# A first layer whose late chunks are cut another way, with two x blocks moved between DMA queues and a centring in two pieces, in a recommendation tower on eight cores

## The chip, the cores and the metric

The kernel runs on the eight cores of one Trainium2 chip, with 256 of the 2048 rows of the input on each. No core sends anything to another. The metric is the device time of the slowest core, in microseconds. On each core TensorE (PE) multiplies, ScalarE (ACT) and VectorE (DVE) prepare operands and finish results, GpSimd (POOL) computes a few small vectors and issues some DMAs, and SyncE (SP) issues all the others. SP's DMAs run on the hardware queue (q1), POOL's on the software queue (q0); both use the same 16 DMA engines.

## What is computed

```python
linear_out = x @ linear_w + linear_b
deep_out = silu(silu(x @ deep1_w + deep1_b) @ deep2_w + deep2_b)
cross_out = (x * (x @ cross_w.T) + cross_b) @ proj_w + proj_b
combined = concatenate([linear_out, deep_out, cross_out], axis=-1)
combined = (combined - bn_mean) * rsqrt(bn_var + 1e-3) * bn_gamma + bn_beta
out = silu(combined @ out_w + out_b)
out = (out - mean(out)) * rsqrt(var(out) + 1e-6) * ln_gamma + ln_beta   # over a row
```

All is float32; x is 2048x1024, the five layer weights are 1024x1024, out_w is 3072x1024.

## The kernel before, in words

**Splitting.** Every operand is split into a high part in float32r (ACT copies it) and a low part, the rest (DVE subtracts). A product is high times high and low of the activations in one matmul of 512 columns (`hi_step`), plus low times high in one of 256 (`lo_step`). One pair of 128x128 weight block and x block takes one `hi_step` and one `lo_step`.

**Layers and chunks.** The weights arrive as 64 chunks of 512 KB, in order: deep1, cross, deep2, proj, linear (8 each), then the output layer's 24. `w_raw` and `w_split` hold 6 chunks each, so chunk c takes the place of chunk c - 6. From the second layer on, chunk t holds the eight blocks k of one output tile t, and PE runs eight high steps (L368) and eight low steps (L372) for it. The last stage (`z_step`, L385 to L390) computes out in banks.

**First layer.** Its chunks 0 to 7 are cut otherwise, since x arrives at the same time: x has eight blocks k of 128 features (`X_PIECES`, 128 KB each), and a tile m needs all of them. Before, an even chunk holds the blocks of x blocks k = c, c + 1 for tiles 0 to 3, an odd chunk those of the same two x blocks for tiles 4 to 7. `LEAD` cuts the chunks into 17 pieces: three for chunk 0 and two halves for each other chunk; the text calls them 0a, 0b, 0c, 1a, 1b, ... 7b. `lead_steps` says which (k, m) a piece holds, and `x_with` which x blocks must be there first. An odd chunk's pieces are read from HBM in rows of 1 KB, an even chunk's in rows of 2 KB.

**Order on the engines.** ACT (L426, L430) and DVE (L529, L534) go through the pieces in order, each time with the x blocks that the piece is the first to need ahead of it, and wait for each by its own semaphore. PE goes through the pieces too. For chunks below `OUTER` it runs the high steps when the high part is there (`w_hi`) and then the low ones; from `OUTER` on it waits for the low part (`w_ready`) and runs `feature_step`, low and high in turn. `chunk_done` counts chunks below `OUTER` and then tiles of later layers; `first_layer_done` counts finished tiles of the first.

**DMA order.** SP issues x block 0, 0a, 0b, x block 1, 0c, 1a and so on. POOL issues x blocks 2 to 7 (L691), each pair behind a wait: blocks 2 and 3 when x block 0 is split, 4 and 5 when chunk 0 is split, 6 and 7 when chunk 1 is split (`w_ready` at `split_count`). Then follow `prm` (all biases and batch-norm vectors, L692), POOL's small computations from it, and, behind `chunk_done` 8, the three 512 KB loads of `out_bias`, `ln_gamma` and `ln_beta` (L713 to L715).

**Later order.** With tile t of the first layer ACT and DVE also split a later chunk (`split_with`): 9, 10, 11 with tiles 0, 1, 2, and 12 with tile 4. At the end `centre(1)` subtracts the mean from the second half of the rows and multiplies by `ln_gamma`, in the three pieces in which it lies in PSUM banks 2, 4 and 5 (L642), and `finish` multiplies by rstd and adds `ln_beta` (L651), piece by piece, each followed by its store.

Of the kernel before, what the change touches and what calls it, by code (L numbers as in the profile page):

```python
# [16 lines left out]
P = 128  # L17
# [5 lines left out]
BANKS = 8  # L23
Q = 256
WIDE = 4
OUTER = 6
LAYERS = ("deep1", "cross", "deep2", "proj", "linear")
TILES = len(LAYERS) * K
CHUNKS = TILES + 3 * K
# [35 lines left out]

LEAD = ((0, 0, 256), (0, 256, 512), (0, 512, D)) + tuple((c, lo, lo + 512) for c in range(1, K) for lo in (0, 512))


def lead_steps(piece):

    c, lo, hi = piece
    for at in range(lo, hi, P):
        if c % 2:
            yield 2 * (c // 2) + at // P % 2, WIDE + at // (2 * P)
        else:
            yield 2 * (c // 2) + at // (WIDE * P), at // P % WIDE


def split_count(c):
# [4 lines left out]
def rec_tower(nc, x_t, stream, params, rows, out):  # L86
    ctx = ExitStack()
    with ctx:  # L88
# [95 lines left out]
        def wait_chunk_used(eng, c):  # L184
            if c < OUTER:
                eng.wait_ge(chunk_done, c + 1)
            elif c < K:
                eng.wait_ge(first_layer_done, WIDE if c == OUTER else K)
            else:
                eng.wait_ge(chunk_done, OUTER + c - K + 1)  # L190

        def split_with(t):

            if t < SPLIT + OUTER - K - 1:
                return K + 1 + t
            if t == WIDE:
                return SPLIT + OUTER
            return t + AHEAD if t >= K else None  # L200

        def x_piece_of(k):
# [55 lines left out]
        @block.sync  # L258
        def _(sp):
            def load_x(i):  # L260
                lo, hi = X_PIECES[i]
                if lo > 1:
                    return
                sp.dma_start(x_raw[:, lo:hi, :], x_t[lo:hi].rearrange("k p r -> p k r")).then_inc(x_loaded[i], 16)  # L264

            def lead_source(i):

                c, lo, hi = LEAD[i]
                if c % 2:
                    pair = stream[WIDE + lo // (2 * P):WIDE + hi // (2 * P), :, c // 2 * 2 * P:(c // 2 + 1) * 2 * P]  # L270
                    return pair.rearrange("m p n -> p m n")
                return stream[c // 2, :, lo:hi]

            def lead_target(i):

                return lead(w_raw, i).rearrange("p (m n) -> p m n", n=2 * P) if LEAD[i][0] % 2 else lead(w_raw, i)

            for i, (c, _, _) in enumerate(LEAD):
                for piece in x_with(i):
                    load_x(piece)  # L280
                if c >= RAW:
                    sp.wait_ge(w_ready, split_count(c - RAW))
                sp.dma_start(lead_target(i), lead_source(i)).then_inc(lead_loaded[i], 16)  # L283
            for c in range(K, CHUNKS):

                sp.wait_ge(w_ready, split_count(c - RAW))
                sp.dma_start(w_raw[:, c % RAW, :], stream[c]).then_inc(w_loaded[c % RAW], 16)
            for i, (r, lo, hi) in enumerate(STORES):

                sp.wait_ge(y_final, i + 1)  # L290
                sp.dma_start(out[r * P:(r + 1) * P, lo:hi], y[:, r, lo:hi]).then_inc(y_stored, 16)
            sp.wait_ge(y_stored, 16 * len(STORES))
# [3 lines left out]
        def _(pe):  # L296
# [21 lines left out]

            def first_tile(k, m):

                at = m % WIDE * 2 * P + k % 2 * P if m >= WIDE else k % 2 * N + m * P
                c = 2 * (k // 2) + m // WIDE
                return (w_split[:, c % SPLIT, h, at:at + P] for h in range(2))


# [199 lines left out]
        def _(dve):  # L525
# [108 lines left out]
            def centre(r):  # L634

                dve.wait_ge(stats_ready, D // Q * (r + 1))
                nc.vector.bn_aggr(mv[:, r, :], stats[:, r, :, :].rearrange("p h s -> p (h s)")).then_inc(mv_ready, 1)  # L637
                dve.wait_ge(mv_ready, r + 1)

                parts = [(z_out(p), p[1], p[2]) for p in Z_PIECES if p[0] == 1] if r else [(y[:, 0, :], 0, D)]  # L640
                for part, lo, hi in parts:
                    nc.vector.scalar_tensor_tensor(out=part, in0=part, scalar=mv[:, r, 0:1], in1=ln_gamma[:, lo:hi],  # L642
                                                   op0=ALU.subtract, op1=ALU.mult).then_inc(y_centred, 1)

            def finish(i):

                r, lo, hi = STORES[i]
                part = z_out(Z_PIECES[i]) if r else y[:, r, lo:hi]
                dve.wait_ge(y_centred, i if r else 1)
                dve.wait_ge(rstd_ready, r + 1)  # L650
                nc.vector.scalar_tensor_tensor(out=y[:, r, lo:hi], in0=part, scalar=rstd[:, r:r + 1],  # L651
                                               in1=ln_beta[:, lo:hi], op0=ALU.mult, op1=ALU.add).then_inc(y_final, 1)
# [20 lines left out]
        def _(pool):  # L673
# [6 lines left out]
                pool.wait_ge(pool_chain, links[0])  # L680

            for i, (lo, hi) in enumerate(X_PIECES):
                if lo < 2:
                    continue
                if lo == 2:
                    pool.wait_ge(x_ready, 1)
                elif lo % 2 == 0:
                    pool.wait_ge(w_ready, split_count(lo // 2 - 2))  # L690
                pool.dma_start(x_raw[:, lo:hi, :], x_t[lo:hi].rearrange("k p r -> p k r")).then_inc(x_loaded[i], 16)  # L691
            pool.dma_start(prm[:, :], params).then_inc(prm_loaded, 16)  # L692
            link(nc.gpsimd.memset(exps[:, :], -0.5))
            link(nc.gpsimd.memset(bn_eps[:, :], BN_EPS))
# [71 lines left out]
```

## Time and profile before

| what | value |
|---|---|
| median of 3 runs | 194.84 us (194.71 to 194.9) |
| profiled execution, its own time | 195.3 us |
| its span on the slowest core (7) | 193.3 us |
| spans of the eight cores | 191.6 to 193.3 us |
| PE, DVE, ACT, POOL busy | 184.0, 129.6, 110.8, 16.4 us |
| first matmul of the first layer, core 7 | 7.83 us |
| first matmul of the second layer, core 7 | 31.51 us |

A span runs from a core's first to its last instruction; the time of the profiled execution is 2.0 us longer than the longest span. All times in the rows count from the start of the span. A DMA is listed twice: the issuing instruction with the queue (SPq, POOL), and its landing, which is when its semaphore says that all data are there. Views are of core 7, the slowest, unless another is named.

### The profile page before, as it was taken

The numbers are of one execution on the slowest core, as the hardware profiler recorded it, in microseconds if no ns is written. First come the engines' busy times: TensorE is split into PE (matmuls) and PEld (weight loads), VectorE is DVE, ScalarE is ACT, GpSimd is POOL, SyncE is SP. The second block draws the span as 40 slices with busy tenths as digits, with TensorE's granted clock in tenths as the row PEclk, the third lists the DMA queues.
The fourth block names the chain that finished last, engine by engine and source line by source line (L and its number), as shares of the span: only waits on it lengthen the run. The fifth ranks groups of instructions, "written<-read, shape, count | busy, mean of one in ns | idle before, by whom it ended". The sixth has DMA issues, their size and how long they took to land.

```text
span 193.3 us, 2704 instructions; the slowest of 8 cores (191.6 to 193.3 us)
## 1 busy us (share of the span) xinstructions
PE 184.0 (95%) x974; PEld 159.0 (82%) x974; DVE 129.6 (67%) x203; ACT 110.8 (57%) x192; POOL 16.4 (8%) x30
## 2 busy tenths in 40 slices
PE   7799899999999999999999999999999999999960
PEld 7688788888888888888888888888888888888850
DVE  1265589769999787789876777844543455363684
ACT  3365589789997866789567656843344333421120
POOL 0260591210000000000000000000000000000310
PEclk9999999999999999999999999999999999999997
DMA  3999999999977967556887676689765670000023
GB/s 33 301 268 299 322 295 277 314 220 218 336 275 237 241 191 213 147 186 204 213 278 204 191 205 175 182 213 298 216 181 187 199 210 3 0 0 0 3 109 109
DMA packets 13309, 37.47 MB, mean 194 GB/s; under 512 B 1440, under 2 KB 4256, under 8 KB 13296
## 3 DMA queue, kind: packets, MB, share of 16 engines
q1 hardware_dynamic: 12544, 34.87, 61.3%
q0 software_dynamic: 752, 2.43, 5.3%
q8 instruction: 8, 0.13, 0.3%
q14 instruction: 5, 0.04, 0.1%
HBM read 36.25 MB, written 1.05 MB: 193 GB/s over the span
## 4 chain that ended last, share of the span: by engine, by line
PE 85%; DMA 7%; SPq 4%; DVE 2%; issue 1%; ACT 1%; DVEq 0%
PE bank L368 30%; PE bank L372 16%; PE bank L385 11%; PE bank L390 11%; PE bank L387 11%; DMA w_raw<-stream 7%; SPq L283 3%; PE bank L299 3%; PE bank L304 1%; DVE y L651 1%; DVE bank L642 1%; SPq L264 0%; ACT w_split L430 0%; DVE stats L632 0%; DVEq L88 0%
## 5 line engine op out<-in xcount | busy, mean ns | idle before, releaser
L542 DVE TENSOR_TENSOR w_split<-w_raw,w_split 128x1024 fp32r<-128x1024 f32 x56 | 68.5, 1224 | 35.3 <-ACT w_split L438 35.2
L438 ACT ACTIVATE w_split<-w_raw 128x1024 fp32r<-128x1024 f32 x56 | 58.8, 1052 | 28.7 <-PE bank L390 28.0
L368 PE MATMUL bank<-x_split,w_split 128*128 128x512 f32 x128 | 32.0, 392 | 0.0
L368 PEld LDWEIGHTS bank<-x_split,w_split 128*128 128x128 f32 x128 | 23.1, 189 | 4.1
L299 PE MATMUL bank<-x_split,w_split 128*128 128x512 f32 x64 | 19.3, 400 | 1.6 <-ACT w_split L430 1.6
L372 PEld LDWEIGHTS bank<-x_split,w_split 128*128 128x128 f32 x128 | 17.5, 190 | 1.2
L372 PE MATMUL bank<-x_split,w_split 128*128 128x256 f32 x128 | 17.8, 282 | 0.0
L534 DVE TENSOR_TENSOR w_split<-w_raw,w_split 128x512 fp32r<-128x512 f32 (+1 forms) x17 | 11.1, 662 | 7.5 <-ACT w_split L430 7.4
L368 PE MATMUL bank<-h_split,w_split 128*128 128x512 f32 x64 | 16.0, 392 | 0.0
L368 PE MATMUL bank<-cross_split,w_split 128*128 128x512 f32 x64 | 16.0, 392 | 0.0
L464 ACT ACTIVATE lows<-bank,shift,scale 128x256 f32<-128x256 f32 x16 | 9.0, 561 | 10.9 <-PE bank L372 10.9
L430 ACT ACTIVATE w_split<-w_raw 128x512 fp32r<-128x512 f32 (+1 forms) x17 | 10.0, 602 | 7.4 <-DMA w_raw<-stream 7.2
L299 PEld LDWEIGHTS bank<-x_split,w_split 128*128 128x128 f32 x64 | 11.1, 188 | 3.8 <-ACT w_split L430 2.1
L721 POOL TENSOR_TENSOR rstd<-mv,ln_eps 128x1 f32<-128x1 f32 x2 | 1.4, 702 | 146.7 <-DVE mv L637 146.7
L387 PE MATMUL bank<-w_split,h_split 128*128 128x512 f32 (+1 forms) x38 | 13.5, 356 | 0.0
L385 PE MATMUL bank<-w_split,h_split 128*128 128x512 f32 (+1 forms) x38 | 13.5, 356 | 0.0
L368 PEld LDWEIGHTS bank<-h_split,w_split 128*128 128x128 f32 x64 | 11.5, 189 | 2.1
L368 PEld LDWEIGHTS bank<-cross_split,w_split 128*128 128x128 f32 x64 | 11.5, 189 | 2.1
L390 PE MATMUL bank<-w_split,h_split 128*128 128x512 f32 (+1 forms) x38 | 12.9, 355 | 0.0
L387 PE MATMUL bank<-w_split,deep_norm 128*128 128x512 f32 x32 | 12.5, 389 | 0.0
L385 PE MATMUL bank<-w_split,deep_norm 128*128 128x512 f32 x32 | 12.5, 389 | 0.0
L385 PE MATMUL bank<-w_split,proj_norm 128*128 128x512 f32 x32 | 12.4, 389 | 0.0
(75 smaller groups left out, 276.2 us busy)
## 6 DMA issues: line engine op xcount, KB each, us to landing
w_raw<-stream SPq DMA_DIRECT2D x56, 512.0 KB, 4.9
w_raw<-stream SPq DMA_DIRECT2D x15, 256.0 KB, 11.1
x_raw<-x_t POOLq DMA_DIRECT2D x6, 128.0 KB, 7.6
out<-y SPq DMA_DIRECT2D x3, 256.0 KB, 2.3
out_bias<-rows POOLq DMA_DIRECT2D x1, 512.0 KB, 8.4
ln_gamma<-rows POOLq DMA_DIRECT2D x1, 512.0 KB, 10.7
ln_beta<-rows POOLq DMA_DIRECT2D x1, 512.0 KB, 15.0
x_raw<-x_t SPq DMA_DIRECT2D x2, 128.0 KB, 4.5
```

The source lines that it names most:

```text
L283: sp.dma_start(lead_target(i), lead_source(i)).then_inc(lead_loaded[i], 16)
L299: return nc.tensor.matmul(bank[:, b, :], w, act[:, k, :, :].rearrange("p h r -> p (h r)"), start=k == 0, stop=k == K - 1)
L368: nc.tensor.matmul(bank[:, t % BANKS, :], hi[:, k, :], source[layer][:, k, :, :].rearrange("p h r -> p (h r)"), start=k == 0, stop=False)
L372: last = nc.tensor.matmul(bank[:, t % BANKS, 0:R], lo[:, k, :], source[layer][:, k, 0, :], start=False, stop=k == K - 1)
L385: nc.tensor.matmul(z_out(p), hi, w_hi_part[:, p[1]:p[2]], start=q == first, stop=False, skip_group_check=joins)
L387: nc.tensor.matmul(z_out(p), hi, w_lo_part[:, p[1]:p[2]], start=False, stop=False, skip_group_check=joins)
L390: last = nc.tensor.matmul(z_out(p), lo, w_hi_part[:, p[1]:p[2]], start=False, stop=q in stops or p is WHOLE and q == tail - 1, skip_group_ ...
L430: nc.scalar.activation(lead(w_split[:, :, 0, :], i), lead(w_raw, i), ACT.Copy).then_inc(w_hi, 1)
L438: nc.scalar.activation(w_split[:, c % SPLIT, 0, :], w_raw[:, c % RAW, :], ACT.Copy).then_inc(w_hi, 1)
L464: done = nc.scalar.activation(low, part, ACT.Identity, bias=shift[:, at:at + 1], scale=scale[:, at:at + 1])
L534: nc.vector.tensor_tensor(lead(w_split[:, :, 1, :], i), lead(w_raw, i), lead(w_split[:, :, 0, :], i).bitcast(F32), ALU.subtract).then_inc( ...
L542: nc.vector.tensor_tensor(w_split[:, c % SPLIT, 1, :], w_raw[:, c % RAW, :], w_split[:, c % SPLIT, 0, :].bitcast(F32), ALU.subtract).then_ ...
```

## The change

Four edits.

1. `by_block` and `lead_steps` cut the first layer anew. Chunks 0, 1, 4, 5 hold tiles 0 to 3 for x blocks 0 and 1, 2 and 3, 4 and 5, 6 and 7. Chunks 2 and 3 hold tiles 4 to 7 for x blocks 0 to 3, one tile to a piece; chunks 6 and 7 hold tiles 4 to 7 for x blocks 4 to 7, likewise. All rows of HBM are 2 KB, but for 0a and 0b.
2. x blocks 2 and 3 are issued by SP, ahead of 1a and 1b. POOL issues x blocks 4 and 5 when chunk 0 is split, 6 and 7 when chunk 2 is split, and `prm` when chunk 4 is.
3. `OUTER` is 5, so chunk 5 runs by `feature_step` too. Chunk 12 is split with tile 5 rather than tile 4, and waits that name chunks or tiles follow.
4. `centre(1)` has two operations rather than three: bank 2, and banks 4 and 5 in one of 2 x 256.

```diff
-OUTER = 6
+OUTER = 5
+def by_block(c):
+    return c // 4 * 2 + c % 4 if c % 4 < 2 else None
 def lead_steps(piece):
     c, lo, hi = piece
     for at in range(lo, hi, P):
-        if c % 2:
-            yield 2 * (c // 2) + at // P % 2, WIDE + at // (2 * P)
+        if by_block(c) is not None:
+            yield 2 * by_block(c) + at // (WIDE * P), at // P % WIDE
         else:
-            yield 2 * (c // 2) + at // (WIDE * P), at // P % WIDE
+            yield c // 4 * 4 + at // P % 4, WIDE + c % 2 * 2 + at // (4 * P)
...
-            if t < SPLIT + OUTER - K - 1:
+            if t < 3:
                 return K + 1 + t
-            if t == WIDE:
-                return SPLIT + OUTER
+            if t == WIDE + 1:
+                return K + WIDE
...
             def load_x(i):
                 lo, hi = X_PIECES[i]
-                if lo > 1:
+                if lo > 3:
                     return
...
-                parts = [(z_out(p), p[1], p[2]) for p in Z_PIECES if p[0] == 1] if r else [(y[:, 0, :], 0, D)]
-                for part, lo, hi in parts:
+                if r:
+                    (_, lo, hi, _), (_, mid, end, _) = Z_PIECES[2:4]
+                    parts = [(z_out(Z_PIECES[2]), ln_gamma[:, lo:hi]),
+                             (bank[:, Z_PIECES[3][3]:Z_PIECES[3][3] + 2, 0:end - mid],
+                              ln_gamma[:, mid:D].rearrange("p (b n) -> p b n", b=2))]
...
-                if lo < 2:
+            chunk_split = {4: 0, 6: 2}
+                if lo < 4:
                     continue
-                if lo == 2:
-                    pool.wait_ge(x_ready, 1)
-                elif lo % 2 == 0:
-                    pool.wait_ge(w_ready, split_count(lo // 2 - 2))
+                if lo in chunk_split:
+                    pool.wait_ge(w_ready, split_count(chunk_split[lo]))
                 pool.dma_start(x_raw[:, lo:hi, :], x_t[lo:hi].rearrange("k p r -> p k r")).then_inc(x_loaded[i], 16)
+            pool.wait_ge(w_ready, split_count(4))
             pool.dma_start(prm[:, :], params).then_inc(prm_loaded, 16)
```

On POOL, the head of its program before: six loads of x blocks 2 to 7, with a wait ahead of each pair, and `prm` right behind them.

```order
L691 DMA x_raw<-x_t 128x256 [waits x_ready]
L691 DMA x_raw<-x_t 128x256
L691 DMA x_raw<-x_t 128x256 [waits w_ready]
L691 DMA x_raw<-x_t 128x256
L691 DMA x_raw<-x_t 128x256 [waits w_ready]
L691 DMA x_raw<-x_t 128x256
L692 DMA prm<-params 128x136
```

The same place of the changed program: x blocks 4 and 5, then 6 and 7, then `prm`.

```order
L699 DMA x_raw<-x_t 128x256 [waits w_ready]
L699 DMA x_raw<-x_t 128x256
L699 DMA x_raw<-x_t 128x256 [waits w_ready]
L699 DMA x_raw<-x_t 128x256
L701 DMA prm<-params 128x136 [waits w_ready]
```

The pair of x blocks 2 and 3 is gone from POOL. The last pair's wait counts 5 split pieces before and 7 now, and `prm` has a wait of its own, for 11.

On ACT, the stretch from piece 4a on before; `lead_loaded9` is piece 4a, `lead_loaded11` is 5a, and `x_loaded6` is x block 6.

```order
L426 ACTIVATE x_split<-x_raw 128x256 [waits x_loaded4]
L430 ACTIVATE w_split<-w_raw 128x512 [waits lead_loaded9]
L426 ACTIVATE x_split<-x_raw 128x256 [waits x_loaded5]
L430 ACTIVATE w_split<-w_raw 128x512 [waits lead_loaded10]
L430 ACTIVATE w_split<-w_raw 128x512 [waits lead_loaded11]
L430 ACTIVATE w_split<-w_raw 128x512 [waits lead_loaded12]
L426 ACTIVATE x_split<-x_raw 128x256 [waits x_loaded6]
L430 ACTIVATE w_split<-w_raw 128x512 [waits lead_loaded13,chunk_done]
L426 ACTIVATE x_split<-x_raw 128x256 [waits x_loaded7]
```

The same stretch of the changed program.

```order
L429 ACTIVATE x_split<-x_raw 128x256 [waits x_loaded4]
L433 ACTIVATE w_split<-w_raw 128x512 [waits lead_loaded9]
L429 ACTIVATE x_split<-x_raw 128x256 [waits x_loaded5]
L433 ACTIVATE w_split<-w_raw 128x512 [waits lead_loaded10]
L429 ACTIVATE x_split<-x_raw 128x256 [waits x_loaded6]
L433 ACTIVATE w_split<-w_raw 128x512 [waits lead_loaded11]
L429 ACTIVATE x_split<-x_raw 128x256 [waits x_loaded7]
L433 ACTIVATE w_split<-w_raw 128x512 [waits lead_loaded12]
L433 ACTIVATE w_split<-w_raw 128x512 [waits lead_loaded13,chunk_done]
```

x block 6 moved from behind piece 5b to ahead of 5a, and x block 7 to ahead of 5b; DVE's order moved in the same way.

## Rows read from the trace of the kernel before

**Rows 1.** The chain in order of time (start us, us, what): TensorE's last piece of it.
```profile
186.47 0.13 PE bank L390
```
**Rows 2.** The chain in order of time: ahead of piece 5a.
```profile
8.21 14.03 DMA w_raw<-stream
```
**Rows 3.** Timeline of PE (start us, us, instruction, idle before): pieces 4b, 5a, first of layer 2.
```profile
20.80 1.09 PE L299 MATMUL bank<-x_split,w_split 128*128 128x512 f32 x4
...
22.95 1.19 PE L299 MATMUL bank<-x_split,w_split 128*128 128x512 f32 x4 [0.59 <-ACT w_split L430]
...
31.51 1.98 PE L368 MATMUL bank<-x_split,w_split 128*128 128x512 f32 x8
```
**Rows 4.** Timeline of POOL, its DMAs in the order of its program.
```profile
4.92 1.24 POOL L691 DMA_DIRECT2D x_raw<-x_t  x2 [4.47 <-DVE x_split L529]
10.43 1.06 POOL L691 DMA_DIRECT2D x_raw<-x_t  x2 [4.27 <-DVE w_split L534]
12.04 1.06 POOL L691 DMA_DIRECT2D x_raw<-x_t  x2 [0.55 <-DVE w_split L534]
13.10 0.53 POOL L692 DMA_DIRECT2D prm<-params  x1
```
**Rows 5.** L691's six loads, issue to landing: cores 7 and 2.
```profile
DMA to landing us min/median/max: 7.4/7.6/8.3
```
```profile
DMA to landing us min/median/max: 6.6/8.7/9.4
```
**Rows 6.** The DMA issued at 4.54 us (piece 2b): issue, and us to landing.
```profile
4.54 0.78 SPq L283 DMA_DIRECT2D w_raw<-stream  x1
```
```profile
w_raw<-stream SPq DMA_DIRECT2D x1, 256.0 KB, 9.1
```
**Rows 7.** Timeline of ACT and of DVE: x block 2, piece 2a, DVE at 0c, 2a and 2b.
```profile
12.46 0.42 ACT L426 ACTIVATE x_split<-x_raw 128x256 fp32r<-128x256 f32 x1 [1.44 <-DMA x_raw<-x_t]
12.79 0.61 ACT L430 ACTIVATE w_split<-w_raw 128x512 fp32r<-128x512 f32 x1
```
```profile
9.44 0.69 DVE L534 TENSOR_TENSOR w_split<-w_raw,w_split 128x512 fp32r<-128x512 f32 x1 [0.45 <-ACT w_split L430]
13.44 0.69 DVE L534 TENSOR_TENSOR w_split<-w_raw,w_split 128x512 fp32r<-128x512 f32 x1
14.38 0.69 DVE L534 TENSOR_TENSOR w_split<-w_raw,w_split 128x512 fp32r<-128x512 f32 x1
```
**Rows 8.** Stretches of core 7: us; busy us of the engines; PEclk, DMA share, GB/s.
```profile
9.00:13.00 4.00, 4.00 (x23) 3.34 (x22) 2.17 (x4) 2.21 (x5) 2.02 (x4) 1.00 1.02 281
22.00:26.00 4.00, 3.41 (x22) 2.86 (x21) 3.07 (x6) 3.67 (x8) 3.92 (x2) 1.00 0.99 318
189.00:190.00 1.00, 0.00 (x0) 0.00 (x0) 1.00 (x3) 0.00 (x0) 0.00 (x0) 1.00 0.00 0
190.00:191.00 1.00, 0.00 (x0) 0.00 (x0) 0.77 (x2) 0.00 (x0) 0.00 (x0) 0.72 0.15 59
```
**Rows 9.** Timeline of DVE at the end: centring in three, then the finish.
```profile
187.79 0.76 DVE L642 SCALAR_TENSOR_TENSOR bank<-bank,mv,ln_gamma 128x512 f32<-128x512 f32 x1
188.46 0.88 DVE L642 SCALAR_TENSOR_TENSOR bank<-bank,mv,ln_gamma 128x256 f32<-128x256 f32 x2
189.24 1.53 DVE L651 SCALAR_TENSOR_TENSOR y<-bank,rstd,ln_beta 128x512 f32<-128x512 f32 x3
```
**Rows 10.** ACT's first silu and its split of chunk 13; the chain at PE's tile 13.
```profile
29.64 0.51 ACT L486 ACTIVATE vals<-totals,prm 128x256 f32<-128x256 f32 x1 [0.38 <-DVE totals L560]
...
42.41 1.05 ACT L438 ACTIVATE w_split<-w_raw 128x1024 fp32r<-128x1024 f32 x1
```
```profile
45.61 1.84 PE bank L368 x8
```
**Rows 11.** SP's load beside the row vectors' loads, to landing; the chain at tile 19.
```profile
w_raw<-stream SPq DMA_DIRECT2D x1, 512.0 KB, 13.8
```
```profile
62.37 1.84 PE bank L368 x8
```

More of the change, by code:

```diff
@@ L187, in wait_chunk_used @@
             elif c < K:
-                eng.wait_ge(first_layer_done, WIDE if c == OUTER else K)
+                eng.wait_ge(first_layer_done, WIDE if c == OUTER else 2 * (c - OUTER) + WIDE)
             else:
@@ L268, in lead_source @@
                 c, lo, hi = LEAD[i]
[L269 to L276, printed above, removed]
+                if by_block(c) is None:
+                    _, m = next(lead_steps(LEAD[i]))
+                    return stream[m, :, c // 4 * N:(c // 4 + 1) * N]
+                return stream[by_block(c), :, lo:hi]
             for i, (c, _, _) in enumerate(LEAD):
@@ L282, in _ @@
                     sp.wait_ge(w_ready, split_count(c - RAW))
-                sp.dma_start(lead_target(i), lead_source(i)).then_inc(lead_loaded[i], 16)
+                sp.dma_start(lead(w_raw, i), lead_source(i)).then_inc(lead_loaded[i], 16)
             for c in range(K, CHUNKS):
@@ L319, in first_tile @@
             def first_tile(k, m):
-                at = m % WIDE * 2 * P + k % 2 * P if m >= WIDE else k % 2 * N + m * P
-                c = 2 * (k // 2) + m // WIDE
+                if m < WIDE:
+                    c, at = k // 4 * 4 + k // 2 % 2, k % 2 * N + m * P
+                else:
+                    c, at = k // 4 * 4 + 2 + (m - WIDE) // 2, m % 2 * N + k % 4 * P
                 return (w_split[:, c % SPLIT, h, at:at + P] for h in range(2))
@@ L638, in centre @@
                 dve.wait_ge(mv_ready, r + 1)
-                parts = [(z_out(p), p[1], p[2]) for p in Z_PIECES if p[0] == 1] if r else [(y[:, 0, :], 0, D)]
-                for part, lo, hi in parts:
-                    nc.vector.scalar_tensor_tensor(out=part, in0=part, scalar=mv[:, r, 0:1], in1=ln_gamma[:, lo:hi],
+                if r:
[3 more added lines that the diff above has]
+                              ln_gamma[:, mid:D].rearrange("p (b n) -> p b n", b=2))]
+                else:
+                    parts = [(y[:, 0, :], ln_gamma[:, :])]
+                for part, gamma in parts:
+                    nc.vector.scalar_tensor_tensor(out=part, in0=part, scalar=mv[:, r, 0:1], in1=gamma,
                                                    op0=ALU.subtract, op1=ALU.mult).then_inc(y_centred, 1)
@@ L648, in finish @@
                 part = z_out(Z_PIECES[i]) if r else y[:, r, lo:hi]
-                dve.wait_ge(y_centred, i if r else 1)
+                dve.wait_ge(y_centred, min(i, 3) if r else 1)
                 dve.wait_ge(rstd_ready, r + 1)
```

## The prediction, made before the changed kernel ran

> **What bounds the kernel now.** I read the page for the span (193.3 us), then the chain of work that ended last in order of time, then timelines of the engines where the chain changes hands. From 22.95 us on the chain is TensorE without a break until 186.47 + 0.13 = 186.6 us [rows 1]; behind it lie one silu piece, the statistics, the centring, the finish and the store. Ahead of 22.95 us it is one DMA: piece 5a of the weights, issued by SP at 8.21 us and landed 14.03 us later, at 22.24 us [rows 2]. So the second layer and all after it start when the first layer's last six pieces have run, and these wait for 5a. TensorE began piece 4b at 20.80 us and 5a at 22.95 us [rows 3]. From there six pieces (5a to 7b) take 31.51 - 22.95 = 8.56 us, 1.43 us a piece, so 5a could have begun at about 22.2 us: the stall is 0.75 us. That is all that a better order of the loads can give back at this point. The DMA engines are full all through this stretch (share 1.02 at 9 to 13 us, 0.99 at 22 to 26 us [rows 8]), so what counts is what is asked for when.
>
> **The loads that are moved.** x blocks 2 and 3 go to SP's queue, ahead of 1a and 1b. They take their place in a queue that is served in order, and piece 2b has the same bytes ahead of it as before: it landed at 4.54 + 9.1 = 13.64 us [rows 6] with x blocks 2 and 3 issued by POOL at 4.92 us [rows 4]. It may come a little earlier, since 1a and 1b lose their 1 KB rows and the queues don't mix until x block 4. If that lifted 9 to 13.6 us from 281 to 318 GB/s [rows 8], it would be 4.6 x (1 - 281/318) = 0.54 us; the other end is nothing. I take 0.25 us, so 13.4 us. ACT and DVE now split x blocks 2 and 3 ahead of 1a and 1b, 0.33 us each on ACT (12.46 to 12.79 us [rows 7]). That makes these pieces later by some tenths, and any small stall there is taken up by the wait at 5a, which doesn't depend on it.
>
> **The load that decides.** x blocks 6 and 7 are needed by pieces 5a and 5b now, one chunk earlier than before, and POOL issues them one chunk later: behind the split of chunk 2 instead of chunk 1. Before, they went out at 12.04 us [rows 4]. Now:
> - 2b lands at 13.4 us. ACT's high part takes 0.61 us and DVE starts the low part 0.65 us after ACT's start, for 0.69 us (12.79, 13.44 us [rows 7]); with 0.02 us to the start that is 1.36 us, so chunk 2 is split at 14.76 us. In the old trace this end came at 14.38 + 0.69 = 15.07 us.
> - POOL issues 0.30 us after such an end (DVE's 0c ended at 9.44 + 0.69 = 10.13 us [rows 7], POOL's next pair went at 10.43 us [rows 4]): 15.06 us.
> - A load of POOL took 7.4 to 8.3 us to land on core 7, with a median of 7.6, and 6.6 to 9.4 us on core 2, with a median of 8.7 [rows 5]. SP's queue was full then (5a waited in it from 8.21 to 22.24 us [rows 2]), and it will be at 15 us, because SP runs ahead to chunk 7 either way. I take 7.9 us, nearer to core 7, whose piece 2b is the late one: x block 6 lands at 22.96 us.
> - ACT splits x block 6 and only then 5a, and DVE follows. From the landing of an x block to the end of the low part of the piece behind it: 12.44 to 13.44 + 0.69 = 14.13 us, 1.69 us [rows 7]. `OUTER` at 5 makes TensorE wait for that low part. With 0.03 us for the release it starts 5a at 24.7 us.
>
> That is 24.7 - 22.95 = 1.75 us later than before. TensorE would have been ready at 22.2 us, so its stall grows from 0.75 to 2.5 us. Of 5b: x block 7 goes out 0.53 us behind x block 6 (half of 1.06 us [rows 4]), and has 1.43 us until TensorE wants it; it costs nothing unless it lands over 1.4 us behind x block 6. I leave it at 0.
>
> The Trainium skill (DMA: Bandwidth & Descriptors, "Anatomy of one DMA — SWDGE (gpsimd) path") puts such a load at about 2.0 us plus its bytes over 436 GB/s. For 128 KB that is an estimate of 2.3 us from that page, against the 7.4 us of the fastest of six here [rows 5]; by the page x block 6 would be there long before 5a, and the sum would have no term from it. The trace speaks for the longer time, behind a full queue.
>
> **What is hidden.** `prm` goes out when chunk 4 is split rather than at 13.10 us [rows 4]. TensorE began 4b at 20.80 us [rows 3], so chunk 4's split ends near 21 us; with 7.9 us `prm` lands near 29 us. ACT's first silu, which needs it, ran at 29.64 us [rows 10] and sits behind the split of chunk 8, which doesn't come earlier. Should `prm` be late by a microsecond, ACT's splits are late by as much, and they have room: chunk 13's high part was begun at 42.41 us and done at 43.46 us, and TensorE wanted it at 45.61 us [rows 10]. That is 2.1 us, and TensorE itself comes 1.7 us later. Chunk 12's split one tile later has more. The three row vectors now wait for tile 10 rather than 9, one tile of 2.8 us, and what stands beside them is the load of chunk 19 instead of 18. A load beside them took 13.8 us [rows 11]; issued near 45 us it would land near 59 us, its split takes 1.05 us, and TensorE wanted tile 19 at 62.37 us [rows 11]. Hidden too; without the 2.3 us of room that is left each microsecond would count in full.
>
> **The end.** Centring took 189.24 - 187.79 = 1.45 us in three: 0.67 us for 512 columns, 0.78 us for two of 256 [rows 9]. As one of 512 columns over two banks, which the trace doesn't show, it should take 0.67 us as the other did: 0.11 us less. The bounds are a gain of 0.11 us and, if the step between banks costs as much as a second instruction, nothing. I take 0.1 us; it lies on the chain.
>
> **Sum.** 1.75 - 0.1 = 1.65 us on the slowest core. The profiled execution took 195.3 us for a span of 193.3 us, so it would take 196.9 to 197.0 us with the change; it lies 0.46 us above the median of 194.84 us. From that median: 196.5 us.
>
> **The rivals.**
> - *x block 6 comes in time, and 5a's own low half is the wait* (chance 0.08). For it: with x blocks 6 and 7 and `prm` later on, 5a has less beside it and may land at 21.5 to 22.2 us instead of 22.24. Against it: x block 6 would have to land by about 21.5 us, 6.4 us after its issue, under every load in [rows 5]. Then `OUTER` at 5 still costs: the start is 1.36 us after the landing rather than 0.71 us (22.95 - 22.24). 22.9 to 23.6 us, less 0.1 at the end: -0.15 to +0.55 us, 194.7 to 195.4 us.
> - *Faster: the stall at 5a goes* (chance 0.07). It decides from the point where both x block 6 has landed by 20.5 us and 5a by 20.8 us, so that TensorE can go on at 22.2 us. That is a gain of 0.75 + 0.1 us, 194.0 us. For it speaks that the 1 KB rows go and that `prm` leaves the stretch; against it that x block 6 would have 5.4 us. The page's 2.3 us, above, is this case as far as x block 6 goes.
> - *The clock falls in the longer stall* (chance 0.03). TensorE's granted clock was 1.00 through 189 to 190 us, 3 us after its last matmul, and 0.72 on average in the microsecond behind it, on its way to the lower of its two levels [rows 8]. 2.5 us of idle time is less than the row shows it to bear. If it fell for three pieces, these would take 2.86 us each and not 1.43: 4.3 us more, 200.8 us.
> - *The main case* has 0.82.
>
> **How the numbers follow.** Within the main case the load's time is what is unknown: 6.6 us instead of 7.9 gives 195.2 us, 9.4 us gives 198.0 us, and 2b 0.3 us earlier or 0.25 us later moves these by as much. With eight cores the slowest is rarely the one with the lucky load. I give 195.0 to 197.8 us. It leaves out the faster case, the fallen clock and part of the first rival. About 0.2%, 0.4 us, is what a measurement of this kernel can tell from no change. Faster by more: 0.07 and a hundredth; slower: 0.82, 0.03 and a little of the first rival; the rest is no change.
>
> **What would show it.** In the changed kernel's trace: the pair of x blocks 6 and 7 issued near 15.1 us and landed at 22.5 to 24 us; ACT idle ahead of its split of x block 6, ended by that DMA; TensorE idle for about 2.5 us ahead of 5a, which starts near 24.7 us on core 7; the second layer's first matmul at 33.3 us rather than 31.51; no idle time of TensorE from there to the output layer's end; centring in 1.34 us. It is wrong if POOL's load lands in well under 7 us, if chunk 2 is split much before 14.5 us, or if a piece ahead of 5a stalls so that 5a isn't what counts.

## The result and the profile after

The changed kernel took 197.76 us in the median of four runs (197.19, 198.33, 196.6 and 198.91 us), the kernel before 194.87 us on the same chip (194.71 to 195.35). The ratio is 1.0144, with a 95% interval of 1.0106 to 1.0182: slower by 2.9 us, where 1.65 us were predicted. The four runs are 2.3 us apart, those of the kernel before 0.6 us. The profiled execution is the one of 197.19 us, and core 0 was its slowest. In every execution of the first four experiments (E1 to E4), the kernel before included, the cores of one die had a mean clock of about 0.84 and the others of about 0.91, which makes times near 216 us, so these four were run again as E5, E6, E7 and E9, and six single executions like them, in E7, E9 and E10, don't count.

The page of the changed kernel: the span, the granted clock in 40 slices, and the first layer's low steps.

```profile
span 195.4 us, 2703 instructions; the slowest of 8 cores (193.9 to 195.4 us)
...
PEclk9999969999999999999999999999999999999995
...
L305 PE MATMUL bank<-x_split,w_split 128*128 128x256 f32 x64 | 14.0, 292 | 2.1 <-DVE w_split L537 2.1
```

The idle time ahead of the first layer's matmuls was 1.6 us in all before, behind ACT's high parts; now 2.1 us of it stand ahead of L305, behind DVE's low part. And the sixth slice (24.4 to 29.3 us) shows a clock of 0.6. First the wait. The chain of core 0 in order of time (start us, us, what), from piece 2b to 5a:

```profile
5.43 7.63 DMA w_raw<-stream
...
13.08 0.64 ACT w_split L433
...
13.74 0.70 DVE w_split L537
14.45 0.28 issue
14.73 7.04 DMA x_raw<-x_t
...
21.79 0.42 ACT x_split L429
22.20 0.53 ACT w_split L433
...
22.76 0.70 DVE w_split L537
...
23.50 0.39 PE bank L305
```

It reads as the prediction wrote it down: 2b lands (13.06 us), chunk 2 is split (14.44 us), POOL issues x block 6 (14.73 us), it lands 7.04 us later, ACT splits it and then the high part of 5a, DVE the low part, and only then TensorE starts. Where [rows 2] had one load of the weights ahead of 5a, the chain now runs through two loads and two rounds of splitting. POOL's timeline on core 0 (start us, us, instruction, idle time before), to be held beside [rows 4]:

```profile
8.67 1.25 POOL L699 DMA_DIRECT2D x_raw<-x_t  x2 [8.22 <-DVE w_split L537]
14.73 1.06 POOL L699 DMA_DIRECT2D x_raw<-x_t  x2 [4.81 <-DVE w_split L537]
19.58 0.53 POOL L701 DMA_DIRECT2D prm<-params  x1 [3.79 <-DVE w_split L537]
```

The same wait on core 7, whose rows the prediction used [rows 3]: pieces 4b and 5a, then the second layer.

```profile
21.15 0.63 PE L305 MATMUL bank<-x_split,w_split 128*128 128x256 f32 x4
23.98 0.39 PE L305 MATMUL bank<-x_split,w_split 128*128 128x256 f32 x1 [2.19 <-DVE w_split L537]
...
32.41 1.78 PE L371 MATMUL bank<-x_split,w_split 128*128 128x512 f32 x7
```

On the eight cores x block 6 was issued at 14.36 to 15.20 us and landed at 21.65 to 22.68 us, 7.0 to 7.6 us later. TensorE stood still for 0.9 to 2.2 us ahead of 5a. Piece 5a's own data landed at 20.07 us in the mean, where they had landed at 21.25 us before, and nobody could use them. The second layer began at 32.47 us in the mean of the cores, and before at 30.64 us.

Now the clock. Stretches of core 0 of one microsecond each, with the columns of [rows 8]:

```profile
22.00:23.00 1.00, 0.00 (x0) 0.00 (x0) 0.67 (x2) 1.00 (x4) 0.00 (x0) 1.00 1.09 400
23.00:24.00 1.00, 0.50 (x3) 0.46 (x4) 1.00 (x3) 1.00 (x4) 0.00 (x0) 1.00 0.94 334
24.00:25.00 1.00, 1.00 (x5) 0.86 (x4) 1.00 (x3) 1.00 (x3) 0.00 (x0) 0.59 0.70 247
25.00:26.00 1.00, 1.00 (x5) 0.85 (x4) 1.00 (x2) 0.86 (x3) 0.47 (x2) 0.50 1.10 266
26.00:27.00 1.00, 1.00 (x5) 0.81 (x5) 1.00 (x3) 1.00 (x2) 1.00 (x1) 0.50 0.80 320
27.00:28.00 1.00, 1.00 (x6) 0.86 (x5) 1.00 (x1) 0.68 (x2) 1.00 (x1) 0.70 1.02 385
28.00:29.00 1.00, 1.00 (x7) 0.88 (x6) 0.91 (x3) 1.00 (x3) 1.00 (x1) 1.00 1.03 410
```

The clock was still 1.00 in the stall, and fell to 0.50, the level of 1.2 GHz, at 24.2 us, 0.7 us after TensorE had taken up work again, until 27.6 us. The matmuls show what it cost. TensorE's timeline on core 0: 5a, the first high step of 5b and of 6a, and the second layer's first.

```profile
23.50 0.39 PE L305 MATMUL bank<-x_split,w_split 128*128 128x256 f32 x1 [2.07 <-DVE w_split L537]
23.73 0.39 PE L300 MATMUL bank<-x_split,w_split 128*128 128x512 f32 x1
...
25.91 0.63 PE L300 MATMUL bank<-x_split,w_split 128*128 128x512 f32 x1
...
28.08 0.39 PE L300 MATMUL bank<-x_split,w_split 128*128 128x512 f32 x1
...
33.51 1.98 PE L371 MATMUL bank<-x_split,w_split 128*128 128x512 f32 x8
```

5a and 5b took 25.91 - 23.73 = 2.18 us and 28.08 - 25.91 = 2.17 us instead of 1.40 us each, so the clock took 1.55 us. The other seven cores kept 1.00 here, core 7 among them, though it stood still for longer (2.19 us). Behind the second layer's start nothing more is lost: 195.4 - 33.51 = 161.9 us on core 0, and 193.3 - 31.51 = 161.8 us before.

At the end, DVE's centring and finish on core 0, which answer to [rows 9]:

```profile
189.80 1.42 DVE L652 SCALAR_TENSOR_TENSOR bank<-bank,mv,ln_gamma 128x512 f32<-128x512 f32 x2
191.12 1.52 DVE L661 SCALAR_TENSOR_TENSOR y<-bank,rstd,ln_beta 128x512 f32<-128x512 f32 x3
```

191.12 - 189.80 = 1.32 us, and 1.45 us before.

### The profile page after: what moved, and what is told of

The parts are those of the page before. It is cut to its first block, busy times and chain, and to the rows that moved or that the text cites. A ratio compares the mean times of both kernels' runs of the same rounds, so it can differ in the third digit from the quotient of the medians.

```text
span 195.4 us, 2703 instructions; the slowest of 8 cores (193.9 to 195.4 us)
## 1 busy us (share of the span) xinstructions
PE 185.5 (95%) x974; PEld 160.6 (82%) x974; DVE 130.1 (67%) x202; ACT 111.8 (57%) x192; POOL 16.0 (8%) x28
## 3 DMA queue, kind: packets, MB, share of 16 engines
q0 software_dynamic: 656, 2.17, 4.8%
## 4 chain that ended last, share of the span: by engine, by line
PE 85%; DMA 8%; SPq 2%; DVE 2%; ACT 1%; issue 1%; DVEq 0%
PE bank L371 30%; PE bank L375 16%; PE bank L393 11%; PE bank L390 11%; PE bank L388 11%; DMA w_raw<-stream 4%; DMA x_raw<-x_t 4%; PE bank L300 3%; PE bank L305 2%; SPq L284 1%; SPq L269 1%; DVE w_split L537 1%; ACT w_split L433 1%; DVE bank L652 0%; DVEq L94 0%
## 5 line engine op out<-in xcount | busy, mean ns | idle before, releaser
L371 PE MATMUL bank<-x_split,w_split 128*128 128x512 f32 x128 | 32.0, 392 | 0.0
L371 PEld LDWEIGHTS bank<-x_split,w_split 128*128 128x128 f32 x128 | 23.1, 189 | 4.1
L300 PE MATMUL bank<-x_split,w_split 128*128 128x512 f32 x64 | 21.1, 417 | 0.0
L375 PEld LDWEIGHTS bank<-x_split,w_split 128*128 128x128 f32 x128 | 17.5, 190 | 1.3
L375 PE MATMUL bank<-x_split,w_split 128*128 128x256 f32 x128 | 17.8, 282 | 0.0
L467 ACT ACTIVATE lows<-bank,shift,scale 128x256 f32<-128x256 f32 x16 | 9.0, 563 | 13.4 <-PE bank L375 13.4
L305 PE MATMUL bank<-x_split,w_split 128*128 128x256 f32 x64 | 14.0, 292 | 2.1 <-DVE w_split L537 2.1
L305 PEld LDWEIGHTS bank<-x_split,w_split 128*128 128x128 f32 x64 | 11.5, 200 | 3.2 <-DVE w_split L537 2.3
L300 PEld LDWEIGHTS bank<-x_split,w_split 128*128 128x128 f32 x64 | 12.0, 200 | 2.2
L390 PE MATMUL bank<-w_split,deep_norm 128*128 128x512 f32 x32 | 12.5, 389 | 0.0
```

Of the source, the lines that this page charges most:

```text
L300: return nc.tensor.matmul(bank[:, b, :], w, act[:, k, :, :].rearrange("p h r -> p (h r)"), start=k == 0, stop=k == K - 1)
L305: return nc.tensor.matmul(bank[:, b, 0:R], w, act[:, k, 0, :], start=False, stop=False)
L371: nc.tensor.matmul(bank[:, t % BANKS, :], hi[:, k, :], source[layer][:, k, :, :].rearrange("p h r -> p (h r)"), start=k == 0, stop=False)
L375: last = nc.tensor.matmul(bank[:, t % BANKS, 0:R], lo[:, k, :], source[layer][:, k, 0, :], start=False, stop=k == K - 1)
L390: nc.tensor.matmul(z_out(p), hi, w_lo_part[:, p[1]:p[2]], start=False, stop=False, skip_group_check=joins)
L467: done = nc.scalar.activation(low, part, ACT.Identity, bias=shift[:, at:at + 1], scale=scale[:, at:at + 1])
```

## The experiments

**Three theories.** *Issue and need*: the loss comes from x block 6 being asked for late and wanted early, with some 7 us from issue to landing; either cause alone would do little. *Clock*: the part that exceeds the prediction, and the scatter, come from cores whose clock falls after the stall. *New cut*: the cut itself costs something elsewhere, in early pieces that need x blocks 2 and 3 sooner. Each run says below what each theory expected of it.

### The gate back to chunk 1 (E1, E5)

```diff
-            chunk_split = {4: 0, 6: 2}
+            chunk_split = {4: 0, 6: 1}
```

> The changed kernel, but x blocks 6 and 7 are issued by GpSimd when chunk 1 is split, as before the change, not chunk 2. If their late issue is the cause, they go out near 12 us instead of 14.7 us and land near 20 us; TensorE's stall ahead of piece 5a shrinks from 2.1 to 2.7 us on the eight cores to under 0.7 us, no core's granted clock falls there, and the time is 193.9 to 195.0 us. If the new cut itself, the low part that 5a now waits for, or the load of x blocks 2 and 3 on SyncE costs the time, the stall stays over 1.5 us and the time stays above 196.5 us.

E1 took 216.29 us in a set in which the kernel before took 215.72 us. Its trace had x block 6 issued at 11.8 to 13.4 us, and no stall at 5a on five cores (0.3 to 1.07 us on the three others); with TensorE at 0.81 of its clock in this stretch, that says little. The stalls of the changed kernel were 0.9 to 2.2 us, not the 2.1 to 2.7 us that the expectation names. E5 is the same kernel again.

> Again the changed kernel with x blocks 6 and 7 issued when chunk 1 is split, on a chip that is to give full clock. Late issue as the cause: x block 6 lands near 20 us, TensorE's stall ahead of 5a is under 0.7 us on every core, the granted clock stays 1.00 there, and the time is 193.9 to 195.0 us, against 194.9 us before and 197.8 us with the change. The new cut or the wait for the low part as the cause: above 196.5 us.

E5 took 195.81 us, ratio 1.0044 (1.003 to 1.0058), against 194.91 us. Ten runs lie within 0.9 us, and no core's clock fell in the trace. POOL's second pair and TensorE's 5a on core 7:

```profile
12.88 1.06 POOL L699 DMA_DIRECT2D x_raw<-x_t  x2 [2.06 <-DVE w_split L537]
```

```profile
22.26 0.39 PE L305 MATMUL bank<-x_split,w_split 128*128 128x256 f32 x1 [0.26 <-DVE w_split L537]
```

Issued 1.84 us earlier, the load shortens the stall on this core from 2.19 to 0.26 us. One number in the program gives back 2.0 of the 2.9 us and the scatter with it. 0.9 us stay: the stalls went as expected, the time stayed 0.8 us above the range expected for it.

### Matmuls of zeros in the stall (E2, E6)

```diff
+            pe.wait_ge(ones_ready, 2)
+            for _ in range(10):
+                nc.tensor.matmul(bank[:, 0, 0:P], zeros[:, :], ones[:, :], start=False, stop=False)
```

They stand between 4b and 5a and add zero to bank 0.

> The changed kernel with ten matmuls of zero weights (2.2 us at full clock by the warm-up's pitch of 0.22 us) added into bank 0 ahead of the wait for piece 5a, so that TensorE isn't idle in the stall; the results don't change. If a fall of the granted clock behind the stall adds to the slowest core (0.83 over 20 to 30 us on core 0 of the profile after), all cores show 1.00 there, no piece of the first layer takes 2 us or more, and the median falls by 1 to 2 us to 195.8 to 196.8 us with less scatter. If the clock has no part, it stays at 197 to 198.5 us, or grows where the filling outlasts the stall.

E2 took 217.61 us, the longest of its set. The same kernel again:

> Again the changed kernel with ten matmuls of zero weights ahead of the wait for 5a. If the fall of the clock behind the stall makes the slowest core slow, the median falls from 197.8 us to 195.8 to 196.8 us, and the granted clock is 1.00 at 20 to 30 us on all cores. If the stall alone counts, it stays at 197 to 198.5 us.

E6 took 197.04 us (196.65 to 197.33), ratio 1.0109 (1.0078 to 1.0141). Its TensorE on core 0, the fill and 5a, and the stretches of the same core:

```profile
22.64 2.39 PE L348 MATMUL bank<-ones,zeros 128*128 128x128 f32 x20
24.79 0.36 PE L306 MATMUL bank<-x_split,w_split 128*128 128x256 f32 x1
```

```profile
20.00:24.00 4.00, 4.00 (x29) 3.64 (x29) 2.58 (x6) 2.22 (x5) 0.88 (x4) 1.00 1.00 326
24.00:28.00 4.00, 4.00 (x28) 3.62 (x27) 3.22 (x6) 2.58 (x5) 0.00 (x0) 1.00 1.02 327
```

The clock stays at 1.00 on every core, and the four runs are 0.7 us apart instead of 2.3. But the filling is longer than the stall: here it takes TensorE 24.79 - 22.64 = 2.15 us (x block 6 landed at 22.19 us, and by the 1.73 us from that landing to 5a in the changed kernel 5a could have begun at 23.9 us), and from the first layer's first matmul to the second layer's it took 26.01 us in the mean of the cores, against 25.76 us in the changed kernel, clock fall included. The two medians have intervals that overlap, so the gain of 0.7 us is not shown by them, and 197.04 us lies in the range expected for the stall alone, just above the one for the clock. What is shown is that with TensorE kept at work the clock stayed up in all four executions (no core's mean under 0.988), and that even then the kernel is slower by 2.1 us.

### All x blocks on SP's queue (E3, E7)

`load_x` loses its `if lo > 3: return`, and POOL loads none. Each x block is then issued by SP ahead of the first piece that needs it.

> The changed kernel with x blocks 4 to 7 issued by SyncE too, each ahead of the piece that first needs it, and none by GpSimd. If the long way of the software queue is the cause, x block 6 lands beside piece 5a, near 20 us, 5a starts within 1.5 us of its landing, and the time is 194.0 to 195.3 us. If bytes ahead of 5a are what counts rather than the queue, 5a starts no earlier than 23.5 us and the time is 196 us or more.

E3 took 215.95 us; six cores had no stall at 5a, cores 0 and 4 had one of 0.35 and 0.44 us, again at 0.81 of the clock.

> Again the changed kernel with x blocks 4 to 7 on SyncE's queue. If GpSimd's long issue to landing, begun late, is the cause, there is no stall at 5a on any core but for 0.3 us, and the time is 193.9 to 195.0 us. If the bytes ahead of 5a count, 196 us or more.

E7 took 195.37 us, ratio 1.0032 (1.0012 to 1.0052). Five cores had no stall at 5a, three had one of 0.17, 0.3 and 1.25 us, and core 2 had one of 0.47 us a piece later. The longest is on core 3; its chain ahead of 5a, in order of time:

```profile
11.22 10.23 DMA w_raw<-stream
...
21.48 0.64 ACT w_split L431
...
22.14 0.70 DVE w_split L535
...
22.89 0.39 PE bank L303
```

No x block is in it any more, only 5a's own load, 10.23 us in the queue, and 1.4 us of splitting behind it. So waiting for x block 6 was the loss, as in E5, and taking it away gives the same 2 us and a little more (2.4 us). 0.5 to 0.9 us stay either way; time and longest stall both lie above what was expected.

That doesn't make POOL's queue the slow one. The loads of x in the page of the changed kernel (core 0) and in that of E7 (core 1): count, KB each, median us from issue to landing.

```profile
x_raw<-x_t POOLq DMA_DIRECT2D x4, 128.0 KB, 7.5
```

```profile
x_raw<-x_t SPq DMA_DIRECT2D x8, 128.0 KB, 8.4
```

In E7 x block 6 took 6.3 to 10.0 us in SP's queue, 8.3 us in the mean of the cores, against 7.3 us in POOL's. It came in time because SP issued it at 10.3 us and POOL at 14.8 us. What costs is the late issue, as in E5, and not the queue.

### The high steps of chunk 5 first (E8)

```diff
+                if piece[0] == OUTER:
+                    pe.wait_ge(w_hi, i + 1)
...
+                    pe.wait_ge(w_ready, i + 1)
...
+                    continue
```

Chunk 5 runs its four high steps behind the first wait and its four low steps behind the second, as it did before; x block 6 stays late.

> The changed kernel, but chunk 5's pieces run as in the kernel before: four high steps when the high part is there, then four low ones. TensorE then starts 5a right after ScalarE's high part instead of 0.7 us later behind VectorE's low part: the stall ahead of 5a is 0.6 to 0.7 us shorter, but the low steps wait for the same low part 0.9 us on, so the second layer starts 0.3 to 0.7 us earlier and the time is 196.6 to 197.4 us. If the wait for the low part were the main cause, the time would go back to 195 us.

E8 took 196.01 us, ratio 1.0074 (1.0045 to 1.0103). TensorE on core 7 at 5a:

```profile
22.42 1.16 PE L355 MATMUL bank<-x_split,w_split 128*128 128x512 f32 x4 [0.82 <-ACT w_split L447]
```

TensorE waits for the high part and not the low one, and the stalls at 5a are 0.4 to 1.95 us. The first layer took 24.83 us in the mean of the cores, from its first matmul to the second layer's, against 25.76 us after the change: 0.93 us less, of which 0.19 us is the clock of one core in eight. The stall at 5a itself went from 1.53 to 0.98 us in the mean. The median fell by 1.75 us, to 0.6 us below the range expected. Two of the six runs (197.04 and 197.13 us) each have a core with a mean clock of 0.980 or 0.982, the other four (195.87 to 196.08 us) none under 0.986. The shorter stall thus gives its own length. That falls of the clock become rarer, two executions of six after three of four, is likely but not shown by so few.

### The old cut with the late gate (E4, E9)

```diff
-                    pool.wait_ge(w_ready, split_count(lo // 2 - 2))
+                    pool.wait_ge(w_ready, split_count(lo - 4))
```

The kernel before, with x blocks 6 and 7 issued behind chunk 2 instead of chunk 1. It has the late issue alone, since it needs them from 6a on.

> The kernel before, with one edit: x blocks 6 and 7 are issued when chunk 2 is split rather than chunk 1 (and the parameters right behind them). In the old cut they are first needed by pieces 6a and 7's, near 25.7 us, so if the loss comes from late issue and early need together, this kernel stays within 0.5 us of the one before (194.5 to 195.4 us), with 5a a little earlier. If late issue alone costs, through the DMA engines or the clock, it is 196 us or more.

E4 took 215.67 us against 215.72 us, and no core stood still at 5a, at 0.81 of the clock.

> Again the kernel before with only the issue of x blocks 6 and 7 (and the parameters behind them) moved from the split of chunk 1 to that of chunk 2. Late issue is harmless where the x block is needed a chunk later: no stall over 0.3 us ahead of 6a on any core, and the loads that no longer run beside 5a let it land a microsecond earlier, so its stall (0.2 to 0.6 us on four of eight cores before) goes: 194.3 to 194.9 us. If late issue costs by itself, it is 195.5 us or more.

E9 took 194.46 us against 194.92 us, ratio 0.9971 (0.9958 to 0.9984): a gain. ACT's timeline on core 7, from x block 4 to 6a:

```profile
17.07 0.42 ACT L426 ACTIVATE x_split<-x_raw 128x256 fp32r<-128x256 f32 x1 [2.05 <-DMA x_raw<-x_t]
...
18.22 1.66 ACT L430 ACTIVATE w_split<-w_raw 128x512 fp32r<-128x512 f32 x3
20.87 0.42 ACT L426 ACTIVATE x_split<-x_raw 128x256 fp32r<-128x256 f32 x1 [0.99 <-DMA x_raw<-x_t]
```

and TensorE there, at 4b, 5a and the second layer:

```profile
19.72 1.09 PE L299 MATMUL bank<-x_split,w_split 128*128 128x512 f32 x4
...
21.12 1.09 PE L299 MATMUL bank<-x_split,w_split 128*128 128x512 f32 x4
...
29.58 1.98 PE L368 MATMUL bank<-x_split,w_split 128*128 128x512 f32 x8
```

The three weight pieces 4b, 5a and 5b are split in one go by 19.9 us, so 5a has landed long before TensorE wants it; the stall of [rows 3] is gone. x block 6, issued at 13.89 us, is split from 20.87 us on, when 6a is still some 3 us away. With x blocks 6 and 7 and `prm` out of the way, 5a's data landed at 18.48 us in the mean of the cores, and at 21.25 us before. The late issue is thus no fault in itself. It costs only together with the need that the new cut moves forward.

### Two cures together, and the best version (E10 to E12)

E10 is E9 with the centring in two of the changed kernel.

> The same with the centring in two operations as in the changed kernel. Centring from its first to the first finish takes 1.34 us rather than 1.45 us in the trace, and the time is 0 to 0.1 us less than that of the run before, which a measurement may not tell. If the step between two PSUM banks costs as much as an instruction, there is no difference in the trace either.

E10 took 194.24 us, ratio 0.9965 (0.9945 to 0.9985). It is the fastest of all, ahead of both kernels. The centring took 187.61 - 186.28 = 1.33 us on core 7. Against E9 the time is 0.2 us less, where the step takes 0.1 us less on DVE; the intervals don't tell the two apart.

E11 is the changed kernel with the gate at chunk 1 and the high steps first.

> The changed kernel with x blocks 6 and 7 issued when chunk 1 is split (195.8 us by itself) and chunk 5 by high steps first (196.0 us by itself). If what is left of the loss at 195.8 us is the wait for the low part at 5a, this goes to 194.9 us or less. If it is the stalls ahead of pieces 1a, 1b and 4a, for which x blocks 2 to 4 now come late, it stays at 195.3 to 195.8 us and the stretch from the first layer's first matmul to the second layer's stays over 23.7 us in the mean of the cores (23.5 us before).

E11 took 195.51 us, ratio 1.0019 (1.0005 to 1.0033); two cores still had a stall at 5a, of 0.45 and 0.62 us. That is in the range expected if early stalls are what is left. Against the kernel before it is 0.3 us less than E5 lost, which would be the price of the wait for the low part; the two intervals touch, so it isn't shown.

E12 is the changed kernel with all x blocks on SP and the high steps first.

> The changed kernel with all x blocks on SyncE's queue (195.55 us by itself) and chunk 5 by high steps first. By the wait for the low part: 194.9 us or less. By the stalls ahead of pieces 1a and 1b, which x blocks 2 and 3 cause in SyncE's queue: 195.2 to 195.5 us.

E12 took 195.60 us, ratio 1.0045 (1.0017 to 1.0073): both cures, and no gain over E7's 195.37 us. Its stalls are gone but for 0.47 us at 5a on core 6 and 0.4 us at 5b on core 4, and two other waits stand in their place. The first is in the first pieces, best seen on core 2 of the changed kernel itself, at 0c and 1a:

```profile
8.51 0.64 PE L305 MATMUL bank<-x_split,w_split 128*128 128x256 f32 x4
10.58 1.21 PE L300 MATMUL bank<-x_split,w_split 128*128 128x512 f32 x4 [1.44 <-ACT w_split L433]
```

x blocks 2 and 3 now stand in SP's queue ahead of 1a and 1b. From the layer's first matmul to piece 2a it took 0.40 us longer in the mean of the cores than before the change, 0.55 us in E5 and 0.45 us in E11, and 0.10 us in E9, which has the old cut. This depends on where one counts from: the first matmul came at 7.12 us in the trace before and at 6.65 to 6.71 us in these four, and from the start of the span 2a began at 13.17 us before, at 13.16 after, 13.31 in E5, 13.15 in E11 and 12.81 in E9. Against E9 the new cut loses 0.3 to 0.5 us by either count, against the trace before between nothing and 0.55 us. A long stall at 5a takes this up. Where that is gone, this may count; how much of the 0.5 to 0.9 us that stay it explains is open.

The second is new. E12's slowest core is 7; its chain in order of time, and its TensorE at the start of the second layer:

```profile
16.54 12.12 DMA w_raw<-stream
...
28.69 1.07 ACT w_split L453
...
29.78 1.22 DVE w_split L557
31.01 0.34 DVE totals L575
31.35 0.14 issue
31.49 2.08 PE bank L383 x8
```

```profile
31.49 2.08 PE L383 MATMUL bank<-x_split,w_split 128*128 128x512 f32 x8 [0.86 <-DVE totals L575]
```

The load is chunk 8, behind four more x blocks in SP's queue: it was issued at 15.79 us in the mean of the cores and landed at 27.32, where in E11, with these four on POOL's queue, it was issued at 14.23 and landed at 26.28. On core 7 it landed at 28.66 us, ACT and DVE split it, and DVE came to the sums of tile 0 (`totals`), for which TensorE waited, only at 31.01 us. That is 0.86 us on core 7, 0.63 us on core 3 and 0.24 us on core 5, and no core of E11 waits there. So SP's queue cures one wait and makes another.

### One number for all of them

The second layer's first matmul on the core that begins it last, and the time of the same execution:

| kernel | latest start, us | time, us | time - start |
|---|---|---|---|
| before | 31.51 | 195.3 | 163.8 |
| changed | 33.51 | 197.19 | 163.7 |
| E5 gate at chunk 1 | 31.79 | 195.63 | 163.8 |
| E6 matmuls of zeros | 33.36 | 197.33 | 164.0 |
| E7 x on SP | 31.65 | 195.29 | 163.6 |
| E8 high steps first | 32.00 | 195.87 | 163.9 |
| E9 old cut, late gate | 30.07 | 193.99 | 163.9 |
| E10 E9, centring in two | 30.27 | 194.00 | 163.7 |
| E11 E5 and E8 | 31.78 | 195.50 | 163.7 |
| E12 E7 and E8 | 31.49 | 195.21 | 163.7 |

The last column hardly moves (163.6 to 164.0 us), so all that these edits do happens ahead of the second layer, on the one core that is last there; the 0.1 us of the centring is less than the column's own scatter.

## Why the prediction was partly right

**Right: sign and mechanism.** Every link of the chain is there: the pair behind chunk 2, issued near 15 us; ACT idle ahead of x block 6, ended by that DMA; TensorE idle ahead of 5a for DVE's low part; no idle time from 5b to the output layer's end. E5 and E7 take the wait for the load away in two ways and get 2.0 and 2.4 us back, and E9 shows that the need moved forward is the other half of it. `prm`, the row vectors and the later splits were hidden as costed: 161.9 us against 161.8 us behind the second layer's start.

**Nearly right: the size of the stall on core 7.** The load took 7.5 us there, where 7.9 was taken, and the mean of the cores is 7.3; x block 6 was issued at 14.72 us instead of 15.06. 5a started at 23.98 us, not 24.7, and the stall was 2.19 us, not 2.5. So 5a moved by 1.03 us there and not 1.75: 0.34 us of the difference is the earlier issue, 0.38 us the shorter load. The second layer began at 32.41 us on core 7, 0.90 us later than before, half of what the sum has. That the sum still fits the slowest core is partly luck: other cores came last. Without its fall of the clock core 0 would have begun the second layer at 33.51 - 1.55 = 31.96 us, and the last would have been core 4 at 32.99 us, 1.48 us behind the last one before. In the mean of the cores the start moved by 1.83 us, 0.19 us of it by the clock. The Trainium skill (DMA: Bandwidth & Descriptors, "Anatomy of one DMA — SWDGE (gpsimd) path") makes such a load about 2.0 us plus its bytes over 436 GB/s, an estimate of 2.3 us; no x block of POOL behind SP's full queue came near it here, the fastest on any core taking 6.6 us before the change and 7.0 us after. By that rule 5a would not have waited for x block 6.

**Right: the centring.** 1.32 us, where 1.34 was predicted.

**Wrong: the clock.** The sum had no term for it. The sentence that failed is "2.5 us of idle time is less than the row shows it to bear": the clock at the end of the kernel stayed at 1.00 for 3 us behind the last matmul, and from this one case the prediction gave the fall a chance of 0.03, with nothing for it in the sum. It fell after 2.07 us on core 0 and not after 2.19 us on core 7. So the length of the idle time alone doesn't decide, and with eight cores there are eight chances in each execution. Three of the four runs have a core with a mean clock of 0.979 to 0.982. The fourth has none under 0.989; it took 196.6 us, 1.7 us above the kernel before, the size that was predicted. In the profiled execution core 0 would have had 195.4 - 1.55 = 193.85 us without the fall, and the slowest would have been core 1 with 194.9 us, 1.6 us over the kernel before. If all cores with a mean clock under 0.985 are left aside, the longest span in the four executions is 194.9, 195.1, 194.7 and 194.5 us, which with 2.0 us makes 196.5 to 197.1 us, 1.6 to 2.2 us over the kernel before. So about 1 us of the 2.9 comes with the low clocks, and the median of 197.76 us lies inside 195.0 to 197.8 us by 0.04 us, with a cost in it that the range was not made for: that is luck. The fall in the profiled run is shown by its rows. In the other two it is read from their mean clocks; no trace was taken of them.

A low mean clock goes with the long stall, but not with it alone. Two of six executions of E8 have such a core, none of the 66 that count in E5 to E7 and E9 to E12, and one of the 56 of the kernel before that were measured beside them (0.973, at 198.62 us). E12's longest, 198.12 us, has no core under 0.986 and stays unexplained.

The price of the fall was also off: three pieces at 1.43 us more each were assumed, 4.3 us, and it was two pieces at 0.78 us, 1.55 us; of that 0.5 us counts in the profiled execution, since core 1 came next.

**Wrong in part: small stalls.** "Any small stall there is taken up by the wait at 5a" held as long as that wait was there. Against E9, E5 and E11 lose 0.3 to 0.5 us in the first pieces, which would be a cost of the new cut by itself. And the prediction let 5a land at 21.5 to 22.2 us at best with less traffic beside it; on core 7 it landed at 19.72 us. It came 1.2 us earlier in the mean after the change, and 2.8 us earlier in E9. Why E9 gains so much more stays open: both x blocks and `prm` are 324 KB, which is 1.0 us at 318 GB/s [rows 8].

## What to carry to other kernels

When an order of work is changed so that a tile is needed sooner, look for the load that feeds it and move its gate by as much in the same edit; a load issued behind someone else's progress takes its whole queue time from that moment, 7 to 8 us here in either queue. A late issue alone can be a gain, since it leaves the bandwidth to what is needed first: change the one or the other, and read the landing times of both. Moving loads into another queue moves what stands behind them there. And give any stall of TensorE of about 2 us a second price besides its length: the clock may fall on one of eight cores, as in three executions of four here, and the slowest core is the metric.

## What the runs showed of the hardware

- The granted clock fell to half 0.7 us after work had been taken up again behind 2.07 us of idle time, and was back at full 3.4 us later. On the other cores idle times of 0.92 to 2.19 us had no such effect in the same execution.
- Behind a full queue of SP, the 128 KB of x block 6 took 7.0 to 7.6 us on POOL's queue on all eight cores, within 0.6 us, with issues from 14.4 to 15.2 us. In SP's own queue the same 128 KB took 6.3 to 10.0 us in E7, and 5a's 256 KB took 10.2 us on core 3.
- One DVE operation over two PSUM banks (2 x 256 columns) costs as much as one of 512 in one bank: one of each kind took 1.32 us in all, and the one of 512 by itself 0.67 us before [rows 9].
